# Wide DMA transposes, an earlier quantised input, dummy transposes at the start, and four attention tiles turned by DMA

## Chip, cores and metric

One Trainium2 chip (trn2), one of its cores. The metric is the device time of one execution in microseconds (us), smaller being better; a version's time is the median of its runs. Engines are named TensorE (PE in the rows; PEld is its weight load), VectorE (DVE), ScalarE (ACT), GpSimd (POOL) and SyncE (SP). "SPq" and "ACTq" are the queues from which SyncE and ScalarE issue transfers.

## The reference

One gated layer over `x` of 4 x 512 x 512 (2048 rows of 512, so 16 tiles of 128 rows):

```python
x = x + tanh(g_xattn) * xattn(layernorm(x), ctx)      # 16 heads against 64 context rows per batch entry
x = x + tanh(g_ffn)   * ffn(layernorm(x))
# xattn: q -> latent (w_kc_q) -> scores with rope'd context -> softmax -> context -> w_kc_kv -> Wo
# ffn:   silu(bit_linear(x, gate)) * bit_linear(x, val) -> bit_linear(., out), hidden 2048
# bit_linear: rows of x rounded to integers of -128..127 by their own maximum,
#             weights clipped and rounded to -1, 0, 1 times the mean of their absolute values
```

## The kernel before, in words

All work is ordered by hand: each engine has one program, and semaphores tie them.

**Opening.** Weights of the attention side arrive in head pairs j = 0 to 7 (`wckv`, `wkr`, `wcq`, `wqr`; SP issues them at L254 to L258, in groups given by `FIRST`). Ahead of them SP issues the context `kv` (L250) and the sine table (L251); ScalarE's queue issues the cosine table, `wckv` and `wkr` of group 0 (L459 to L462). TensorE waits for the identity matrix (`s_const`, L679), turns `wcq` of j = 0 (`turn_cq`, L704), turns the rotated context (L740), and then goes through j = 0 to 7 (L688, L693, L704, L716, L723, L734). VectorE takes maxima. Then the score weights `GA` (L775, L505, L1043) and the value weights `VA` (L806, L533, L1057) are made, each as a high and a low f16 part.

**Attention over 16 tiles.** In step t (`attend`) TensorE does scores of tile t in two halves (L830, 12 matmuls each, into banks B01), between them the turn of the next normalised tile (L791), then turns the probabilities of tile t - 1 (`turn_prob`, L844: 8 f32 transposes into bank B23) and last multiplies the probabilities of tile t - 2 by the values (`mix`, L855, 24 matmuls). Scores of tile t + 1 wait until VectorE has subtracted the maxima of tile t (L1173, `a_sub`). VectorE's step is: add the result of tile t - 3 (L1102), maxima (L1152), subtraction (L1173), low part of tile t - 1 (`prob_low`, L1088), `clip` (L1096), sums (L1180), reciprocal, `clip`. ScalarE: high part of tile t - 1 (`prob_high`, L553), exponential (L613), normalised tile (L577), and for the ternary weights the absolute sums (L559, t < 12) and the roundings `tern` (L566, L571, t >= 4). GpSimd multiplies by the reciprocal sums (L398, `a_prob`).

**Ternary weights.** Units of 128 x 1024 are loaded, clipped, rounded and turned by two DMA transposes of 128 x 512 each (`turn_unit`, L290). SP issues everything in one order: in step t the load of a unit, the turn of the unit before it, the loads for the sums of step t + 1.

**Change-over.** Steps 14 and 15 hold more: the biases (`bias_part` on ScalarE, L591 and L593; `bias_rest` on VectorE, L1198), and statistics, normalisation, row maximum and rounding of feed-forward tile 0 (`x_stats`; `x_norm`, L1123 to L1135, at the end of step 14), its cast to integers on ScalarE (`x_integers`, L584, at the head of step 15) and inverse scales on GpSimd (`inverse_rows`, L412 and L416). SP turns the last two units (t = 15, L322), and only then xq(0) (`turn_xq`): one transpose of 128 x 512 (L346) and one of the 128 columns `rcol` (L348). TensorE does `mix(14)` (L950), `turn_prob(15)`, waits for xq(0), starts the first two gate products (L955), does `mix(15)` (L956), and goes on to the 16 feed-forward tiles once the sums of all tiles are added (`a_x1`).

**Feed-forward.** For each tile TensorE does bias rows (L908), gate and value products (L916, 32 matmuls of 512 columns) and the output projection of the tile two back (L938, 16 matmuls, whose turned hidden rows come from four DMA transposes of 128 x 512, L332). The last tile's hidden rows are rounded on VectorE and ScalarE (L1273, L1277, L648), turned, projected, added and stored.

```python
wgT, wvT = ga16[:, :, :, 0, :], ga16[:, :, :, 1, :]           # L109, moving operand of L916: 512 adjacent columns
mm = pe.matmul(bank, xqT[:, s, m, :], w[:, c // 2, m, 512 * (c % 2):512 * (c % 2) + 512], ...)
```

Of the kernel before, what the change touches and what calls it, by code (L numbers as in the profile page):

```python
# [29 lines left out]
P = 128  # L30
# [19 lines left out]
MAXIMA = 2 * NJ + 4  # L50
FIRST = (0, 1, 2, 3, 4, 6, 8)
# [4 lines left out]
MATS = (GATE, OUT, VAL)  # L56


def build(nc, x, ctx_kv, g_x, g_f, Wq, Wcq, Wckv, Wqr, Wkr, Wo, gw, gb, vw, vb, ow, ob, cos_t, sin_t, out):
    ctx = ExitStack()  # L60
    with ctx:
# [38 lines left out]
        probT = raf[:, 2048:4096].bitcast(F16).rearrange("p (s t j n) -> p s t j n", s=2, t=2, j=NJ)  # L100
        unit_s = raf[:, 4096:6144].rearrange("p (s n) -> p s n", s=2)
# [7 lines left out]
        wgT, wvT = ga16[:, :, :, 0, :], ga16[:, :, :, 1, :]  # L109
# [11 lines left out]
        xq = raf[:, 4224:4736].bitcast(BF16).rearrange("p (s n) -> p s n", s=2)  # L121
        xqT = raf[:, 4736:5376].bitcast(BF16).rearrange("p (s m n) -> p s m n", s=2, m=DM + 1)
        rcol = raf[:, 4096:4224].bitcast(BF16).rearrange("p (s g k) -> p s g k", s=2, g=4)
# [83 lines left out]
        l_t = [sem(f"l_t{i}") for i in range(2)]  # L207

# [25 lines left out]

        def v_bank(j, f):

            return (B4B5 if j >= NJ - 2 else B01, B23)[f]
# [11 lines left out]
        def _(sp):  # L249
            sp.dma_start(kv_sb, ctx_v).then_inc(l_kv, 16)  # L250
            sp.dma_start(sin_sb, sin_t[0:P]).then_inc(l_kv, 16)  # L251
            for i in range(NL):
# [4 lines left out]
                sp.dma_start(wcq_sb[:, h, :], Wcq[h].rearrange("h k q -> k h q")).then_inc(l_wcq[i], 16)  # L257
                sp.dma_start(wqr_sb[:, h], Wqr[h].rearrange("h (p c) r -> p h c r", c=3)).then_inc(l_wqr[i], 16)  # L258
# [23 lines left out]
            def turn_unit(m, i, s, q):  # L282

                for a in range(2):
                    if m == OUT:
                        dst = w2T[:, 8 * i + 4 * a:8 * i + 4 * a + 4, bass.ds(P * (2 * q + s), P)]
                    else:
                        col = 256 * (2 * s + i) + P * a
                        dst = (wgT, wvT)[m][:, q, :, col:col + P]
                    sp.dma_start_transpose(out=dst, in_=ternary[:, i, 512 * a:512 * a + 512]).then_inc(l_t[i], 16)  # L290
# [11 lines left out]

            load_sums(0)
            for t in range(NT):
                if t >= TB:
                    for i in range(2):
                        if t > TB:
                            sp.wait_ge(u_tern, 2 * (t - TB) + i - 1)
                        load_unit(unit_p, MATS[t // TB - 1], i, t % 2, t % TB // 2, l_up)
                        if t > TB:  # L310
                            turn_terns(t - 1, i)
                if t + 1 < NM * TB:
                    load_sums(t + 1)
                if t == NM * TB - 1:
# [5 lines left out]
            for i in range(2):  # L320
# [1068 lines left out]
```

## Time and profile before

| | us |
|---|---|
| median of 3 runs | 500.56 (499.61 to 502.32) |
| profiled execution, its own time | 502.13 |
| its span, first to last instruction | 500.3 |
| TensorE busy | 474.5 (95%) |
| VectorE busy | 381.1 (76%) |
| ScalarE busy | 302.3 (60%) |
| GpSimd busy | 123.4 (25%) |
| granted TensorE clock, mean of the span | 0.993 |

The profile is one execution. Busy time of TensorE has modelled ends. The chain of waits is followed back from the last instruction; a timeline row gives start, length, engine, line, operation, output and input, the count merged into the row, and in brackets the idle time ahead of it with what ended it. The time of the execution is 1.83 us over its span, and 1.57 us over the median of the runs.

### The profile page before, as it was taken

What the parts mean: (1) busy time and instruction counts of PE and PEld (TensorE: products, weight loads), DVE (VectorE), ACT (ScalarE), POOL (GpSimd) and SP (SyncE); (2) the same over time, 40 slices, a digit from 0 to 9 for tenths busy, and PEclk for the clock granted to TensorE, in tenths of its full rate; (3) what the DMA queues carried; (4) which work ended last, traced back from release to release, by engine and by line L of the source; (5) the groups of instructions that cost most, each with busy time, mean ns of one, the idle gap of its engine ahead of it and who ended that gap; (6) DMA issues with size and microseconds to landing.
All of it is one profiled execution on the core that took longest, in us unless ns stands there. A gap on an engine that the chain in (4) does not pass through costs nothing.

```text
span 500.3 us, 7321 instructions
## 1 busy us (share of the span) xinstructions
PE 474.5 (95%) x2424; PEld 237.5 (47%) x2424; DVE 381.1 (76%) x734; ACT 302.3 (60%) x433; POOL 123.4 (25%) x183
## 2 busy tenths in 40 slices
PE   4997999999899999999999985999999999999995
PEld 2775884433455555555555432344444444444442
DVE  1378777667867777777876992799999989988782
ACT  2664997646845888888768561346545555455440
POOL 0000000002222333222222321232454443333510
PEclk9999999999999999999999997999999999999999
DMA  8996000057534788798968453023443433333333
GB/s 255 338 394 254 0 1 1 0 194 292 186 107 148 211 211 223 221 236 214 181 137 137 93 95 68 12 58 68 95 89 76 103 83 77 86 86 86 93 80 105
DMA packets 100510, 67.52 MB, mean 135 GB/s; under 512 B 76288, under 2 KB 82944, under 8 KB 99968
## 3 DMA queue, kind: packets, MB, share of 16 engines
q1 hardware_dynamic: 99792, 66.87, 50.4%
q8 instruction: 17, 0.28, 0.3%
q10 hardware_dynamic: 688, 0.26, 0.2%
q14 instruction: 13, 0.11, 0.1%
HBM read 45.61 MB, written 4.19 MB: 100 GB/s over the span
## 4 chain that ended last, share of the span: by engine, by line
PE 80%; DVE 9%; ACT 4%; DMA 3%; SPq 2%; issue 1%; POOL 0%; DVEq 0%; ACTq 0%
PE B L916 23%; PE B L830 13%; PE B L855 13%; PE B L938 9%; PE B L775 5%; PE B L806 5%; PE B L908 2%; PE B L844 2%; PE B L760 1%; PE B L704 1%; PE B L791 1%; PE B L723 1%; PE B L716 1%; SPq L290 1%; DVE RA L1173 1%
## 5 line engine op out<-in xcount | busy, mean ns | idle before, releaser
L916 PE MATMUL B<-GA,RA 128*128 128x512 bf16 x512 | 117.9, 384 | 5.6 <-DMA RA<-RA 5.6
L830 PE MATMUL B<-GA,RA 128*128 128x512 f16 x384 | 88.0, 379 | 1.1 <-DVE RA L1173 1.1
L855 PE MATMUL B<-VA,RA 128*128 128x512 f16 x384 | 86.6, 383 | 1.4 <-DVE RA L1088 1.4
L916 PEld LDWEIGHTS B<-GA,RA 128*128 128x128 bf16 x512 | 47.7, 98 | 66.7 <-issue 8.9
L653 ACT ACTIVATE GA<-B,unscale 128x512 f32<-128x512 f32 x64 | 43.1, 686 | 46.1 <-PE B L916 31.1
L938 PE MATMUL B<-VA 128*128 128x512 bf16 x256 | 60.0, 379 | 2.2 <-DMA VA<-VA 2.2
L855 PEld LDWEIGHTS B<-VA,RA 128*128 128x128 f16 x384 | 37.8, 99 | 45.0 <-issue 4.0
L830 PEld LDWEIGHTS B<-GA,RA 128*128 128x128 f16 x384 | 37.2, 98 | 45.8 <-issue 4.6
L1242 DVE SCALAR_TENSOR_TENSOR VA<-B,unscale,GA 128x512 f32<-128x512 f32 x64 | 47.0, 748 | 13.2 <-PE B L916 10.7
L398 POOL TENSOR_TENSOR RA<-RA,rsum 128x1024 f32<-128x1024 f32 x16 | 36.3, 2270 | 81.2 <-DVE rsum L1184 81.2
L938 PEld LDWEIGHTS B<-VA 128*128 128x128 bf16 x256 | 24.9, 98 | 32.9 <-DVE XA L1290 2.0
L1152 DVE TENSOR_REDUCE smax<-B 128x8 f32<-128x512 f32 x32 | 22.0, 689 | 22.8 <-PE B L830 22.8
L1248 DVE TENSOR_REDUCE hm<-VA 128x1 f32<-128x1024 f32 x31 | 37.7, 1216 | 0.5
L648 ACT ACTIVATE VA<-VA 128x1024 bf16<-128x1024 f32 x31 | 31.0, 1050 | 11.0 <-DVE VA L1273 11.0
L775 PE MATMUL B<-RA,VA 128*128 128x256 f32 x128 | 29.5, 386 | 2.0 <-DVE GA L1043 1.4
L806 PE MATMUL B<-RA 128*64 128x512 f32 x128 | 30.2, 602 | 0.0
L566 ACT ACTIVATE RA<-RA,gam 128x1024 f32<-128x1024 f32 x24 | 27.6, 1148 | 4.1 <-DVE RA L1096 1.7
L1057 DVE SCALAR_TENSOR_TENSOR VA<-B,scl,VA 128x1024 f16<-128x1024 f32 x16 | 20.5, 1283 | 12.2 <-ACT VA L533 12.2
L384 POOL TENSOR_TENSOR rs<-ve,mhalf 128x1 f32<-128x1 f32 x16 | 8.8, 551 | 79.8 <-DVE ve L1071 79.8
L639 ACT ACTIVATE GA<-B,ah 128x512 f32<-128x512 f32 x13 | 8.9, 686 | 32.1 <-POOL XA L433 29.4
L1043 DVE SCALAR_TENSOR_TENSOR GA<-B,scl,GA 128x512 f16<-128x512 f32 x32 | 22.3, 746 | 7.8 <-ACT GA L505 7.7
L613 ACT ACTIVATE RA<-RA,scl 128x1024 f32<-128x1024 f32 x16 | 18.4, 1148 | 15.9 <-DVE RA L1173 15.9
(128 smaller groups left out, 705.6 us busy)
## 6 DMA issues: line engine op xcount, KB each, us to landing
RA<-L_ffn_gate_w SPq DMA_DIRECT2D x16, 512.0 KB, 4.4
RA<-L_ffn_out_w SPq DMA_DIRECT2D x16, 512.0 KB, 4.2
RA<-L_ffn_val_w SPq DMA_DIRECT2D x16, 512.0 KB, 4.6
VA<-L_xattn_Wq SPq DMA_DIRECT2D x4, 1024.0 KB, 11.6
XA<-L_xattn_Wo SPq DMA_DIRECT2D x4, 1024.0 KB, 13.8
XA<-x SPq DMA_DIRECT2D x4, 1024.0 KB, 9.0
out<-XA SPq DMA_DIRECT2D x16, 256.0 KB, 2.2
VA<-L_xattn_w_kc_q SPq DMA_DIRECT2D x4, 384.0 KB, 5.9
```

Source lines behind the costliest of these rows:

```text
L398: pool.tensor_tensor(p, p, rsum[:, s, :].unsqueeze(2).to_broadcast((P, H, L)), ALU.mult).then_inc(a_prob, 1)
L566: act.activation(unit_p[:, i, :], unit_p[:, i, :], ACT.Copy, bias=ROUND, scale=gam[:, 2, m:m + 1])\
L648: act.activation(hq[:, s, half], hid[:, s, half], ACT.Copy, bias=-ROUND).then_inc(f_hq, 1)
L653: act.activation(gate[:, 2 * s + c // 2, 512 * (c % 2):512 * (c % 2) + 512], B01[:, c % 2, :], ACT.Silu, scale=unscale[:, s, 0:1]).then_in ...
L775: mm = pe.matmul((B01, B23)[h % 2][:, mm_, m * BL:(m + 1) * BL], wq_sb[:, h, d0:d0 + P], T_sb[:, h, :], start=True, stop=True)
L806: mm = pe.matmul(v_bank(j, f)[64 * e:64 * e + 64, b % 2, :], W_sb[:, 2 * j + e, b * L:(b + 1) * L], woT[(2 * j + e) % 6], start=True, stop ...
L830: mm = pe.matmul(B01[:, half, :], xnT[:, s, xp, m, :], GA[:, gp, m, b, 512 * half:512 * half + 512], start=(n == 0), stop=(n == 3 * DM - 1))
L855: mm = pe.matmul(B45[s][:, :], probT[:, s, pp, j, :], VA[:, b, vp, j, :], start=(j == 0 and n == 0), stop=(j == NJ - 1 and n == 2))
L916: mm = pe.matmul(bank, xqT[:, s, m, :], w[:, c // 2, m, 512 * (c % 2):512 * (c % 2) + 512], start=(first and m == 0), stop=(not first and ...
L938: mm = pe.matmul((B7, B6)[s][:, :], hqT[:, s, c, :], w2T[:, c, :], start=(c == 0), stop=(c == HC - 1))
L1242: dve.scalar_tensor_tensor(out=hid[:, s, 512 * c:512 * c + 512], in0=bank, scalar=unscale[:, s, 1:2], in1=gate[:, 2 * s + c // 2, 512 * (c ...
L1248: dve.tensor_reduce(hm[:, s, q:q + 1], hid[:, s, 1024 * q:1024 * q + 1024], X, ALU.max, apply_absolute_value=True).then_inc(f_hm, 1)
```

## The change

- The opening: `kv` and sine go from SP's queue to ScalarE's; `wckv` of group 0 goes from ScalarE's queue to SP's, behind `wcq`. TensorE makes 12 f32 transposes of the identity before its first work.
- All DMA transposes of 128 x 512 pairs become one of 128 x 1024 (units of ternary weights, hidden rows); xq and `rcol` become neighbours and are turned in one transpose of 128 x 640. The gate and value weights lie in another order, so that the moving operand of L916 is 4 runs of 128 columns.
- Tiles 2, 3, 12 and 13: ScalarE casts the probabilities from SBUF, VectorE makes the low part from SBUF, and two DMA transposes of 128 x 1024 replace the 8 on TensorE. Their buffers are unused parts of RA and GA.
- `x_norm(0)` goes from the end of step 14 to step 15 behind `prob_low(14)`; the cast of xq(0) behind the exponential of tile 15; the second `bias_rest` behind step 15; SP turns xq(0) ahead of the last two units; `prob_high(15)` and `prob_low(15)` go ahead of xq(1).

```diff
+WARM = 12
+TURNED = (2, 3, 12, 13)
+        parts = raf[:, 6144:8192].bitcast(F16).rearrange("p (s k n) -> p s k n", s=2, k=2)
-        wgT, wvT = ga16[:, :, :, 0, :], ga16[:, :, :, 1, :]
+        wgT, wvT = [ga16[:, :, :, b, :].rearrange("p t u (a m n) -> p t u a m n", a=2, m=DM) for b in range(2)]
+        def prob_parts(t):
+            if t < TB - 1:
+                return parts[:, t % 2]
+            return GA[:, 1, 0:2, 0, :] if t < TB else GA[:, 1, 2 * (t % 2):2 * (t % 2) + 2, 2, :]
...
-            sp.dma_start(kv_sb, ctx_v).then_inc(l_kv, 16)
-            sp.dma_start(sin_sb, sin_t[0:P]).then_inc(l_kv, 16)
...
+                if i == 0:
+                    sp.dma_start(wckv_sb[:, h, :], Wckv[h].rearrange("h k d -> k h d")).then_inc(l_wckv[i], 16)
...
-                for a in range(2):
-                    if m == OUT:
-                        dst = w2T[:, 8 * i + 4 * a:8 * i + 4 * a + 4, bass.ds(P * (2 * q + s), P)]
...
+                if m == OUT:
+                    dst = w2T[:, 8 * i:8 * i + 8, P * (2 * q + s):P * (2 * q + s) + P]
+                else:
+                    dst = ga16[:, q, 2 * s + i, m, :].rearrange("p (c n) -> p c n", n=P)
+                sp.dma_start_transpose(out=dst, in_=ternary[:, i, :]).then_inc(l_t[i], 16)
...
+            def turn_parts(t):
+                sp.wait_ge(a_pTl, 2 * t + 2)
+                if t >= 2:
+                    sp.wait_ge(a_pv, t - 1)
+                for k in range(2):
+                    sp.dma_start_transpose(out=probT[:, t % 2, k], in_=prob_parts(t)[:, k, :]).then_inc(l_p[t % 2], 16)
...
+                        else:
+                            sp.wait_ge(l_p[i], 32 * turned_count(TB - 2 - i))
...
+                if t - 1 in TURNED:
+                    turn_parts(t - 1)
...
-            for i in range(2):
-                sp.wait_ge(u_tern, 2 * (NT - TB) - 1 + i)
-                turn_terns(NT - 1, i)
...
-                    for k in range(2 * q, 2 * q + 2):
-                        sp.dma_start_transpose(out=hqT[:, s, 4 * k:4 * k + 4, :], in_=hq[:, s, 512 * k:512 * k + 512])\
-                          .then_inc(l_hT[s][q], 16)
+                    sp.dma_start_transpose(out=hqT[:, s, 8 * q:8 * q + 8, :], in_=hq[:, s, 1024 * q:1024 * q + 1024])\
+                      .then_inc(l_hT[s][q], 16)
...
-                sp.dma_start_transpose(out=xqT[:, s, 0:DM, :], in_=xq[:, s, :]).then_inc(l_xT[s], 16)
                 sp.wait_ge(f_r, 5 * t + 5)
-                sp.dma_start_transpose(out=xqT[:, s, DM:DM + 1, :], in_=rcol[:, s].rearrange("p g k -> p (g k)"))\
-                  .then_inc(l_xT[s], 16)
+                sp.dma_start_transpose(out=xqT[:, s, :, :], in_=xqr[:, s, :]).then_inc(l_xT[s], 16)
             turn_xq(0, 0)
-            sp.wait_ge(a_pT, 2 * NT - 2)
+            for i in range(2):
+                sp.wait_ge(u_tern, 2 * (NT - TB) - 1 + i)
+                turn_terns(NT - 1, i)
+            sp.wait_ge(a_pT, half_turns(NT - 1))
...
+            act.dma_start(kv_sb, ctx_v).then_inc(l_kv, 16)
+            act.dma_start(sin_sb, sin_t[0:P]).then_inc(l_kv, 16)
             act.dma_start(cos_sb, cos_t[0:P]).then_inc(l_cos, 16)
-            act.dma_start(wckv_sb[:, h, :], Wckv[h].rearrange("h k d -> k h d")).then_inc(l_wckv[0], 16)
...
             def prob_high(t, s):
+                if t in TURNED:
+                    act.wait_ge(a_prob, t + 1)
+                    act.activation(prob_parts(t)[:, 0, :], prob[:, s, :], ACT.Copy).then_inc(a_pTh, 2)
+                    return
...
-                if t == NT - 1:
-                    x_integers(0, 0, 0)
-                elif t:
+                if 0 < t < NT - 1:
                     x_high(t + 1, 1 - s)
...
+                if t == NT - 1:
+                    x_integers(0, 0, 0)
...
             act.activation(spare_act[:, :], ones[:, 0:1], ACT.Silu)
+            prob_high(NT - 1, 1)
             x_integers(1, 1, 0)
-            prob_high(NT - 1, 1)
...
+            for _ in range(WARM):
+                pe.transpose(B01[:, 0, CQ:CQ + P], ident[:, :], ident[:, :])
             turn_cq(0)
...
-                pe.wait_ge(a_pTl, 2 * t + 2)
+                if t in TURNED:
+                    pe.wait_ge(l_p[s], 32 * turned_count(t))
+                else:
+                    pe.wait_ge(a_pTl, 2 * t + 2)
...
+                elif t - 1 not in TURNED:
                     turn_prob(t - 1, 1 - s)
...
-                    mm = pe.matmul(bank, xqT[:, s, m, :], w[:, c // 2, m, 512 * (c % 2):512 * (c % 2) + 512],
+                    mm = pe.matmul(bank, xqT[:, s, m, :], w[:, c // 2, 2 * (c % 2):2 * (c % 2) + 2, :, m, :],
...
             def prob_low(t, s):
+                if t in TURNED:
+                    dve.wait_ge(a_pTh, 2 * t + 2)
+                    dve.tensor_tensor(prob_parts(t)[:, 1, :], prob[:, s, :], prob_parts(t)[:, 0, :], ALU.subtract).then_inc(a_pTl, 2)
+                    return
...
-                if t >= NT - 2:
-                    bias_rest(t - NT + 2)
+                if t == NT - 2:
+                    bias_rest(0)
...
                 if t:
                     prob_low(t - 1, 1 - s)
+                if t == NT - 1:
+                    dve.wait_ge(a_xT, NT)
+                    for part in range(5):
+                        x_norm(0, 0, part)
...
-                if t == NT - 2:
-                    dve.wait_ge(a_xT, NT)
-                    for part in range(5):
-                        x_norm(0, 0, part)
-                    x_unscale(0, 0)
...
-            for part in range(4):
+            x_unscale(0, 0)
+            add(NT - 3, 1)
+            bias_rest(1)
+            prob_low(NT - 1, 1)
+            for part in range(5):
                 x_norm(1, 1, part)
-            add(NT - 3, 1)
-            x_norm(1, 1, 4)
             for part in range(3):
                 x_stats(2, 0, part)
-            prob_low(NT - 1, 1)
```

## Rows read from the trace of the kernel before

**Rows 1.** The page's chain that ended last, shares by engine.

```profile
PE 80%; DVE 9%; ACT 4%; DMA 3%; SPq 2%; issue 1%; POOL 0%; DVEq 0%; ACTq 0%
```

**Rows 2.** Timeline of the opening: start us, us, engine, line, operation.

```profile
0.72 0.46 SPq L250 DMA_DIRECT2D VA<-ctx  x1
1.74 0.44 SPq L257 DMA_DIRECT2D VA<-L_xattn_w_kc_q  x1
1.96 0.29 POOL L376 CAST identb<-ident 128x128 bf16<-128x128 f32 x1
...
6.69 1.52 PE L704 MATMUL B<-ident,VA 128*128 128x128 f32 x6 [6.69 <-DMA VA<-L_xattn_w_kc_q]
...
12.39 1.49 PE L704 MATMUL B<-ident,VA 128*128 128x128 f32 x6
...
16.36 0.84 PE L704 MATMUL B<-ident,VA 128*128 128x128 f32 x6
```

**Rows 3.** Source view of L257: issue of `wcq` to landing, six transfers.

```profile
DMA to landing us min/median/max: 4.8/6.1/7.7
```

**Rows 4.** Chain in order of time, step 4: start us, us, what.

```profile
157.28 0.87 PE B L844 x8
158.15 5.18 PE B L855 x24
```

**Rows 5.** Timeline of steps 14 and 15.

```profile
278.53 1.23 DVE L1173 TENSOR_TENSOR RA<-B,smax 128x1024 f32<-128x1024 f32 x1
...
280.22 5.34 PE L830 MATMUL B<-GA,RA 128*128 128x512 f16 x24
...
283.37 2.39 POOL L398 TENSOR_TENSOR RA<-RA,rsum 128x1024 f32<-128x1024 f32 x1 [4.85 <-DVE rsum L1184]
283.93 2.13 DVE L1123 TENSOR_SCALAR RA<-XA,mv,rs 128x512 f32<-128x512 f32 x1
...
286.25 1.04 ACT L593 ACTIVATE VA<-VA 128x1024 bf16<-128x1024 f32 x1
...
287.19 0.53 DVE L1135 TENSOR_SCALAR RA<-RA,am 128x512 f32<-128x512 f32 x1
```

**Rows 6.** The page's costliest groups, the maxima L1152.

```profile
L1152 DVE TENSOR_REDUCE smax<-B 128x8 f32<-128x512 f32 x32 | 22.0, 689 | 22.8 <-PE B L830 22.8
```

**Rows 7.** Timeline of step 15 and behind it, VectorE.

```profile
290.94 1.22 DVE L1173 TENSOR_TENSOR RA<-B,smax 128x1024 f32<-128x1024 f32 x1
...
301.79 1.29 DVE L1088 TENSOR_TENSOR RA<-B,RA 128x512 f16<-128x512 f32 x2 [0.17 <-ACT RA L553]
```

**Rows 8.** Chain in order of time, change-over to the feed-forward.

```profile
301.60 1.26 SPq L346
...
305.35 3.59 PE B L916 x8
308.95 6.30 PE B L855 x24
```

**Rows 9.** Windows view, 306 to 308 us; the last three columns are PEclk, DMA share, GB/s.

```profile
306.00:308.00 2.00, 2.00 (x6) 0.70 (x5) 0.00 (x0) 0.00 (x0) 0.00 (x0) 0.50 0.85 179
```

**Rows 10.** Source views of L346 (128 x 512) and L348 (128 x 128): ns min/median/max.

```profile
L346 SPq DMA_TRANSPOSE RA<-RA x16: 1194/1224/1265, 301.6 to 465.7; - x16
...
L348 SPq DMA_TRANSPOSE RA<-RA x16: 1230/1232/1934, 302.9 to 467.0; - x16
```

**Rows 11.** Timeline of SP's queue at the end.

```profile
488.61 5.12 SPq L332 DMA_TRANSPOSE VA<-VA  x4
```

**Rows 12.** Chain in order of time, the end.

```profile
492.46 2.53 DMA VA<-VA
495.04 1.92 PE B L938 x8
```

**Rows 13.** Source views of L704 and L844, weight loads: ns min/median/max.

```profile
L704 PEld LDWEIGHTS B<-ident,VA x48: 193/197/230, 6.7 to 36.7; 128*128 128x128 f32 x48
...
L844 PEld LDWEIGHTS B<-ident,RA x128: 138/140/143, 125.7 to 299.3; 128*128 128x128 f32 x128
```

More of the change, by code:

```diff
@@ L120, in build @@
         tob = raf[:, 512:1024]
-        xq = raf[:, 4224:4736].bitcast(BF16).rearrange("p (s n) -> p s n", s=2)
+        xqr = raf[:, 4096:4736].bitcast(BF16).rearrange("p (s n) -> p s n", s=2)
+        xq = xqr[:, :, 0:D]
         xqT = raf[:, 4736:5376].bitcast(BF16).rearrange("p (s m n) -> p s m n", s=2, m=DM + 1)
-        rcol = raf[:, 4096:4224].bitcast(BF16).rearrange("p (s g k) -> p s g k", s=2, g=4)
+        rcol = xqr[:, :, D:D + P].rearrange("p s (g k) -> p s g k", g=4)
         xm = xn
@@ L207, in build @@
         l_t = [sem(f"l_t{i}") for i in range(2)]
+        l_p = [sem(f"l_p{i}") for i in range(2)]
         f_st, f_mv, f_ve, f_rs, f_xm, f_am = (sem(n) for n in ("f_st", "f_mv", "f_ve", "f_rs", "f_xm", "f_am"))
@@ L233, in young, with turned_count, half_turns @@
             return not isinstance(t, int) or t < n
+        def turned_count(t):
+            return len([k for k in TURNED if k <= t and k % 2 == t % 2])
+        def half_turns(t):
+            return 2 * len([k for k in range(t + 1) if k not in TURNED])
+        def prob_parts(t):
+            if t < TB - 1:
+                return parts[:, t % 2]
+            return GA[:, 1, 0:2, 0, :] if t < TB else GA[:, 1, 2 * (t % 2):2 * (t % 2) + 2, 2, :]
         def v_bank(j, f):
@@ L408, in inverse_rows @@
                 if old(t, 2):
-                    pool.wait_ge(l_xT[s], 32 * i)
+                    pool.wait_ge(l_xT[s], 16 * i)
                 for k in range(3):
@@ L547, in prob_high @@
             def prob_high(t, s):
+                if t in TURNED:
+                    act.wait_ge(a_prob, t + 1)
+                    if t == 2 and 0 in TURNED:
+                        act.wait_ge(l_p[s], 32)
+                    act.activation(prob_parts(t)[:, 0, :], prob[:, s, :], ACT.Copy).then_inc(a_pTh, 2)
+                    return
                 for i in range(2):
-                    act.wait_ge(a_pT, 2 * t + i + 1)
+                    act.wait_ge(a_pT, half_turns(t) + i - 1)
                     if old(t, 2) and i == 0:
@@ L876, in attend @@
                 scores(t, s, b, 1)
-                if t:
+                if t == 0:
+                    values(NJ - 1, 0)
+                elif t - 1 not in TURNED:
                     turn_prob(t - 1, 1 - s)
-                else:
-                    values(NJ - 1, 0)
                 if t >= 2:
@@ L894, in bias_rows @@
                 if h == 0:
-                    pe.wait_ge(l_xT[s], 32 * (i + 1))
+                    pe.wait_ge(l_xT[s], 16 * (i + 1))
                 if first:
@@ L935, in project @@
                         pe.wait_ge(f_x3, 1)
[L936 removed]
+                pe.wait_ge(l_hT[s][q], 16 * (i + 1))
                 for c in range(8 * q, 8 * q + 8):
@@ L951, in _ @@
             turn_prob(NT - 1, 1)
-            pe.wait_ge(l_xT[0], 32)
+            pe.wait_ge(l_xT[0], 16)
             pe.wait_ge(a_sub, NT)
@@ L957, in _ @@
             for i in range(2):
-                pe.wait_ge(l_t[i], 32 * (NT - TB))
+                pe.wait_ge(l_t[i], 16 * (NT - TB))
             for t in range(4):
@@ L1170, in attend @@
                 dve.wait_ge(a_max, 2 * t + 2)
-                if t >= 2:
-                    dve.wait_ge(a_pT, 2 * t - 2)
+                if t >= 2 and t - 2 not in TURNED:
+                    dve.wait_ge(a_pT, half_turns(t - 2))
                 dve.tensor_tensor(p, B01[:, :, :].rearrange("p q (h l) -> p (q h) l", l=L),
```

15 lines of the change are left out of this document (5 added, 10 removed).

## The prediction, made before the changed kernel ran

> **What bounds the kernel now.** I read the page's chain that ended last first: 80% of it is TensorE [rows 1]. So what TensorE doesn't do any more is gained where it is back to back, and what it waits for is the rest. The waits view puts nearly all of its waiting into three places: the opening, where it waits for `wcq`; the change-over from attention to feed-forward, where it waits for xq(0); and the end, where it waits for the last turned hidden rows. In between, in steps 3 to 13, the chain is an unbroken run of scores, turn (0.87 us) and values (5.18 us) [rows 4]: the other engines only have to keep up. I take the change at these places.
>
> **1. The opening.** `wcq` is issued at 1.74, third on SP's queue [rows 2], and the first transfer takes the least of the landing times, 4.8 us [rows 3]; TensorE starts at 6.69. With `kv` and sine gone from ahead of it, it is issued at 0.72, the slot that `kv` has: 1.02 us earlier. The two go to ScalarE's queue, which delays the cosine table by two issues of 0.46 us [rows 2]; the rotation is needed only after the first turn of `wcq`, so that costs nothing; if it came late, TensorE would wait at L740 for what the delay exceeds the cover by, below 0.9 us. Everything up to the attention follows TensorE and shifts with it. Gain 1.0 (bounds 0.5 and 1.2).
>
> The 12 dummies: the identity is ready at 2.25 [rows 2]. Six transposes take 1.5 us at the pace of the opening, so 12 take some 2.6 to 3.0 us and are over by about 5.2, ahead of the new landing near 5.5: they delay nothing. Do they raise the clock earlier? The durations show TensorE at the low one of its two levels (1.2 of 2.4 GHz) at the start: six transposes take 1.52 us at 6.69, still 1.49 at 12.39, and 0.84 at 16.36 [rows 2]. The stretch from 6.69 to 13.88 can shrink by half at most, 3.6 us, and by nothing if the clock rises when it did. I take 1.0: the second set of six (0.65) and half as much just before it. The weights of j = 1 are issued half a microsecond earlier and TensorE takes them at 12.39, so they can follow a shift of 2.
> The Trainium skill says in "TensorE: Matmul & The Clock Gate", Part 4: PE-mode transpose, that transposes do not count as TensorE activity in the way matmuls do, so that the full clock isn't granted for them. By it the 12 dummies would raise nothing; the trace agrees so far as the clock is still low at 12.39 after the twelve transposes that lie ahead of it, though matmuls stand between them.
>
> **2. Turned tiles 2 and 3.** Each saves TensorE 8 transposes, 0.87 us [rows 4], in steps 3 and 4, where nothing else holds it. The casts are of the same size: ScalarE's 1024 columns from SBUF against twice 512 from the bank, VectorE's likewise (1.29 for the pair [rows 7]; I take 1.3 for the one wide form, which no row shows). The data is late by two issues and a landing, about 5 us behind the low part, while `mix` of that tile comes a whole step (over 11 us) later: covered. SP is blocked meanwhile in front of the next unit load, which has the same slack. Gain 1.7 (bounds 0 and 1.8).
>
> **3. Tiles 12 and 13 and the change-over.** I lay the new order out in the time of the trace before.
> In step 14 VectorE, held by ScalarE's bias casts, ends the subtraction at 278.53 + 1.23 = 279.8, and the scores of tile 15 start at 280.2 [rows 5]. TensorE is 1.7 us earlier without turns 12 and 13, but the subtraction isn't: only 0.4 of it is kept here. Scores run 279.8 to 285.0. Turn 14 needs the probabilities that GpSimd ends at 283.37 + 2.39 = 285.8 [rows 5]: over at 286.6. `mix(13)` needs the DMAs of tile 13: low part done about 281, two issues of 1.25, the second landing 2.5 to 3.8 behind its issue, so 284.8 to 286.1: in time, by little. `mix(13)` and `mix(14)` at 5.18 [rows 4] run to 297.0. For `mix(14)` the low part of 14 is due at 291.8: ScalarE's last bias cast ends at 287.3 [rows 5], cast and subtraction bring it to 289.
> Turn 15 needs the probabilities of tile 15. Subtraction 15 starts after the second maximum (0.69 [rows 6]), at 286.2 with VectorE's queueing; from a subtraction's start to the ready probabilities the trace has 285.8 - 278.5 = 7.2 [rows 5]. New in that path are `x_norm(0)` and the later cast of tile 14. `x_norm(0)` takes 3.8 us in rows 5 (283.93 to 287.72), of which its first part has 2.13 beside GpSimd's product, where a like operation has 0.53 [rows 5]; it now runs apart from the product, so 2.2. The cast adds 0.6. Sum 296.2, under the 297.0: turn 15 ends at 297.9.
> xq(0): `x_norm(0)` over at 291.4, cast and inverse scales by 292.2, one issue, landed by 295 to 296, ahead of 297.9. So the two products follow at the full clock, 8 matmuls of 0.22 (5.18 over 24), to 299.7. Before they started at 305.35 after the wait, and took 3.59 us at half pace, as did part of `mix(15)`, 6.30 against 5.18 [rows 4, 8]: the granted clock was 0.50 there [rows 9], after TensorE had sat idle for over 5 us. In the new order no idle time of that length is left, so that penalty of about 2.9 us goes too.
> `mix(15)` needs the low part of 15. Before, it is done 12.1 us after the start of subtraction 15 (290.94 to 303.08 [rows 7]), a stretch with ScalarE's two rounds of `tern`, its table load, the cast of xq(1) (0.6) and then the casts of 15. Now the cast of xq(1) stands behind, and `x_norm(0)` and the later cast of 14 stand in it: 286.2 + 12.1 - 0.6 + 2.2 + 0.6 = 300.5. That is the new last wait, 0.8 us. `mix(15)` ends at 305.7; before, at 308.95 + 6.30 = 315.25 [rows 8]. Gain 9.6, with turns 12 and 13 in it. SP's moved turns of the last units are issued by about 297, behind xq(0), and land by 301: needed only after `mix(15)`. Bounds: 10.4 without the last wait, 6.5 if `x_norm(0)` costs 3.8 again and ScalarE's queue adds as much.
>
> **4. Width.** A transpose of 128 columns holds the queue for 1232 ns, one of 512 for 1224 [rows 10]: the cost is that of the instruction, not of the columns. I take 1.25 for 1024 too, and 3.1 to the landing. Bounds: 1.2 and 2.5 for the issue (twice the narrow one), 2.5 and 3.8 for the landing. In the feed-forward TensorE waits for no transpose before the end, so fewer instructions on SP's queue are worth nothing there. At the end four of them start at 488.61 [rows 11], the last at 492.46 with 2.53 to landing, and TensorE starts its last 8 matmuls at 495.04 [rows 12]. New: issues at 488.6 and 489.9, landings 491.7 and 493.0, first 8 matmuls to 493.5, the last 8 behind them. Gain 1.5 (bounds 0 and 2.0).
>
> **5. The moving operand of L916** in four runs of 128 columns: taken at nothing, as a run is still adjacent columns. No row shows it; the bound above is in the last rival. A gain has no reason.
>
> **Sum:** 2.0 + 1.7 + 9.6 + 1.5 = 14.8. The profiled execution, 502.1 with its time outside the span, would go to 487.3; it lies 1.57 over the median of the runs, which would go from 500.56 to 485.8. About 0.5% (2.5 us) is what can be told from no change here.
>
> **The rivals.**
> - *Dummies without effect on the clock.* For it: still low at 12.39. Against: 2.6 us more of work ahead of the rest can only bring the rise forward. It takes 1.0 off: 486.8. Chance 0.17.
> The rule above from the Trainium skill, "TensorE: Matmul & The Clock Gate", is this rival.
> - *A wide transpose costs as two narrow ones.* For it: no row is wider than 512. Against: 128 and 512 cost the same. Then the end gains nothing, and the DMAs of tile 13 hold `mix(13)` for 0.6: 487.9. Chance 0.15.
> - *A new wait at the change-over.* VectorE's `x_norm(0)` in front of the sums of tile 15, or ScalarE's terns and table load in front of its cast, hold the last turn and `mix(15)` by 2 to 3 us more; were TensorE to idle long again, the low clock would come back. For it: my margins there are 0.8 and -0.8 us. 488.3. Chance 0.15.
> - *Slower: the moving operand in four runs.* L916 has 512 matmuls on TensorE's unbroken chain. At 0.029 us more for each the 14.8 are gone; from 0.034 (14.8 + 2.5 over 512) it is slower by over 0.5%. For it: weight loads from columns three apart take 197 ns, from adjacent ones 140 [rows 13]; in that proportion 0.216 becomes 0.304 and the kernel 531. Against: those are single scattered elements, these are runs of 256 bytes. Chance 0.04.
>
> **How the numbers follow.** The forecast has 0.47, the rivals 0.17, 0.15, 0.15 and 0.04, and 0.02 stay for what I don't see. The upper bounds of the gains give 1.2 + 3.6 + 1.8 + 10.4 + 2.0 = 19.0, 481.6; all at once is unlikely, so the range begins at 482.2. It ends at 490.6: the third rival with the first on top, and 1.3 us for the spread of the runs. Faster by over 0.5%: 0.94; within: 0.02; slower: 0.04.
>
> **What would show it.** The first `wcq` turn at 5.6; the six transposes of j = 1 at 0.84 instead of 1.49; no L844 for four tiles and no wait of L855 for a DMA; L916's first eight matmuls in 1.8 us right behind turn 15; granted clock at 1.00 through the change-over; two L332 issues of 1.25 at the end; L916's mean unchanged outside the change-over. Wrong would be: a wait of L855 for a DMA, an idle stretch of more than 2 us ahead of L916, or a longer step per tile in the feed-forward.

## The result and the profile after

| | before | after |
|---|---|---|
| median of the runs, same chip | 501.44 us (499.61 to 502.57, 4 runs) | 489.3 us (487.04 to 489.67, 4 runs) |
| profiled execution, span | 502.13 us, 500.3 us | 489.67 us, 487.9 us |
| ratio | | 0.9752 [0.9707, 0.9797] |

The kernel is 12.1 us faster by the medians and 12.4 by the spans; forecast were 14.8. The part of the miss against 485.8 that isn't the gain's, 0.9 us, is that the kernel before came out at 501.44 here and not at the 500.56 that the sum was taken from.

The page of the changed kernel, the busy time and the chain by engine and by line:

```profile
PE 470.4 (96%) x2404; PEld 235.1 (48%) x2404; DVE 379.7 (78%) x730; ACT 301.8 (62%) x429; POOL 123.8 (25%) x183
...
PE 81%; DVE 8%; DMA 5%; ACT 4%; issue 2%; ACTq 0%; SPq 0%; POOL 0%; DVEq 0%
PE B L954 23%; PE B L893 13%; PE B L865 12%; PE B L976 11%; PE B L810 5%; PE B L841 4%; DMA RA<-L_ffn_gate_w 4%; PE B L946 2%; PE B L879 2%; PE B L795 1%; PE B L826 1%; PE B L756 1%; PE B L749 1%; PE B L737 1%; DMA VA<-rope_cos 1%
```

TensorE is busy 96% of the span. The lines have moved: scores L830 are now L865, turn L844 is L879, values L855 are L893, the products L916 are L954, the down product L938 is L976, `wcq`'s turn L704 is L737. One name is new in the chain: the cosine table's load, which my sum had at nothing.

What TensorE waits for (the waits view, PE; us in total, times, the longest):

```profile
...
PE B L865 <- DVE RA L1215: 2.3, 3, 1.2
PE B L879 <- DVE VA L1095: 1.5, 1, 1.5
...
PE B L775 <- DVE VA L1025: 1.3, 1, 1.3
```

The other waits of 0.6 us and more are also for VectorE, ScalarE or the identity. The wait for xq(0) is gone; for the hidden rows none is left in this trace, and one of 1.0 us in the second trace of this kernel, where it was 2.2 in all before. New are L775's for VectorE's rotation, and one more of the scores for a subtraction (the 1.20 below).

**The opening.** Timeline, 0 to 20 us:

```profile
1.77 0.46 ACTq L487 DMA_DIRECT2D VA<-rope_cos  x1
2.31 2.82 PE L771 MATMUL B<-ident 128*128 128x128 f32 x12 [2.31 <-POOL identb L402]
5.14 1.56 PE L737 MATMUL B<-ident,VA 128*128 128x128 f32 x6
7.02 0.43 DVE L1023 TENSOR_TENSOR VA<-VA 128x256 f32<-128x256 f32 x1 [0.53 <-DMA VA<-rope_cos]
7.96 0.44 PE L775 MATMUL B<-ident,VA 128*128 128x128 f32 x2 [1.27 <-DVE VA L1025]
8.91 0.70 PE L726 MATMUL B<-GA,VA 128*128 128x256 f32 x2 [0.30 <-DVE GA L1027]
10.69 1.06 PE L726 MATMUL B<-GA,VA 128*128 128x256 f32 x2
11.54 1.49 PE L737 MATMUL B<-ident,VA 128*128 128x128 f32 x6
```

`wcq` is turned at 5.14, even before the 5.6 forecast. But the cosine table, issued third on ScalarE's queue, lands at 7.0, and the turn of the rotated rows (L775) waits 1.27 us. Before, the same turn (L740) followed the first `wcq` turn without a wait:

```profile
8.00 0.63 PE L740 MATMUL B<-ident,VA 128*128 128x128 f32 x2
```

The first L726 pair takes 0.70 us (before 1.22), the second 1.06, and the second `wcq` turn still 1.49: the clock had risen and fell again. The windows of that stretch say so too (columns: us, then the busy us of PE, PEld, DVE, ACT and POOL, granted clock, DMA share, GB/s); the waits of L775 and L726 lie in the first of them and just ahead of it:

```profile
8.00:10.00 2.00, 1.32 (x6) 0.68 (x6) 0.42 (x1) 0.35 (x1) 0.00 (x0) 1.00 1.12 324
10.00:12.00 2.00, 1.70 (x7) 1.41 (x8) 0.00 (x0) 0.46 (x2) 0.00 (x0) 0.61 1.13 326
12.00:14.00 2.00, 2.00 (x17) 1.67 (x15) 0.00 (x0) 1.37 (x3) 0.00 (x0) 0.53 1.14 320
```

**The change-over.** Timeline, 277 to 306 us:

```profile
277.29 1.22 DVE L1215 TENSOR_TENSOR RA<-B,smax 128x1024 f32<-128x1024 f32 x1
278.66 5.34 PE L865 MATMUL B<-GA,RA 128*128 128x512 f16 x24 [1.20 <-DVE RA L1215]
284.53 1.09 PE L879 MATMUL B<-ident,RA 128*128 128x128 f32 x8 [0.52 <-POOL RA L424]
285.46 10.52 PE L893 MATMUL B<-VA,RA 128*128 128x512 f16 x48
291.37 1.20 SPq L372 DMA_TRANSPOSE RA<-RA  x1
295.82 1.04 PE L879 MATMUL B<-ident,RA 128*128 128x128 f32 x8
296.69 1.89 PE L954 MATMUL B<-GA,RA 128*128 128x512 bf16 x8
298.79 5.34 PE L893 MATMUL B<-VA,RA 128*128 128x512 f16 x24 [0.21 <-DVE RA L1130]
```

`mix(13)` and `mix(14)` follow without a gap, the first product takes 1.89 us and not the 3.59 of [rows 8], `mix(15)` starts 0.21 us late, where I had 0.8. The windows there have the full clock, where [rows 9] had half (columns as above):

```profile
298.00:300.00 2.00, 1.79 (x9) 0.70 (x8) 1.93 (x5) 0.00 (x0) 0.00 (x0) 1.00 0.38 120
300.00:302.00 2.00, 2.00 (x11) 0.87 (x9) 1.85 (x8) 0.63 (x1) 1.17 (x6) 1.00 0.00 0
```

**The end.** Timeline, 477 to 485 us:

```profile
477.51 2.62 SPq L357 DMA_TRANSPOSE VA<-VA  x2
479.97 0.75 DVE L1330 SCALAR_TENSOR_TENSOR XA<-B,ah,XA 128x512 f32<-128x512 f32 x1 [1.28 <-PE B L976]
480.87 3.61 PE L976 MATMUL B<-VA 128*128 128x512 bf16 x16 [1.03 <-DVE XA L1330]
```

Two issues of 1.3 us instead of four [rows 11]; a transpose of 1024 columns lands 3.2 us behind its issue (forecast 3.1). TensorE's last wait is for VectorE here, and for a landing (1.0 us) in the second trace.

To compare stretches across kernels I cut each chain at four places: A, to the first product behind the attention's scale; B, from there to a fixed row of scores in step 2 (131.16 in the trace before); C, from there to the start of `mix(15)`; D, to the end of the span. All starts are those of the chain.

```
                       A      B       C       D      span
before               49.22  81.94  177.79  191.35   500.3
changed              48.68  83.06  167.05  189.1    487.9
changed, second time 49.10  82.58  167.06  189.06   487.8
```

D of before holds 0.94 us of `mix(15)`'s low pace (6.30 against 5.36 by the chain), which belongs to the change-over. So the spans differ by 0.5 (opening), -1.1 (steps 0 to 2), 11.7 (change-over with tiles 2 and 3) and 1.3 (end); forecast were 2.0, 0, 11.3 and 1.5. Of the kernel before there is one trace only, so the differences of A and B, which vary from trace to trace, are the uncertain ones.

### The profile page after: what moved, and what is told of

The parts are those of the page before. It is cut to its first block, busy times and chain, and to the rows that moved or that the text cites. A ratio compares the mean times of both kernels' runs of the same rounds, so it can differ in the third digit from the quotient of the medians.

```text
span 487.9 us, 7210 instructions
## 1 busy us (share of the span) xinstructions
PE 470.4 (96%) x2404; PEld 235.1 (48%) x2404; DVE 379.7 (78%) x730; ACT 301.8 (62%) x429; POOL 123.8 (25%) x183
## 4 chain that ended last, share of the span: by engine, by line
PE 81%; DVE 8%; DMA 5%; ACT 4%; issue 2%; ACTq 0%; SPq 0%; POOL 0%; DVEq 0%
PE B L954 23%; PE B L893 13%; PE B L865 12%; PE B L976 11%; PE B L810 5%; PE B L841 4%; DMA RA<-L_ffn_gate_w 4%; PE B L946 2%; PE B L879 2%; PE B L795 1%; PE B L826 1%; PE B L756 1%; PE B L749 1%; PE B L737 1%; DMA VA<-rope_cos 1%
## 5 line engine op out<-in xcount | busy, mean ns | idle before, releaser
L954 PE MATMUL B<-GA,RA 128*128 128x512 bf16 x512 | 116.2, 380 | 0.0
L865 PE MATMUL B<-GA,RA 128*128 128x512 f16 x384 | 88.0, 379 | 2.3 <-DVE RA L1215 2.3
L893 PE MATMUL B<-VA,RA 128*128 128x512 f16 x384 | 85.3, 379 | 0.2 <-DVE RA L1130 0.2
L954 PEld LDWEIGHTS B<-GA,RA 128*128 128x128 bf16 x512 | 47.5, 98 | 59.9 <-issue 7.3
L976 PE MATMUL B<-VA 128*128 128x512 bf16 x256 | 59.8, 379 | 1.0 <-DVE XA L1330 1.0
L865 PEld LDWEIGHTS B<-GA,RA 128*128 128x128 f16 x384 | 37.1, 98 | 47.2 <-issue 6.2
L893 PEld LDWEIGHTS B<-VA,RA 128*128 128x128 f16 x384 | 37.5, 98 | 43.5 <-issue 0.7
L976 PEld LDWEIGHTS B<-VA 128*128 128x128 bf16 x256 | 25.0, 98 | 31.5 <-DVE XA L1330 1.5
## 6 DMA issues: line engine op xcount, KB each, us to landing
VA<-L_xattn_Wq SPq DMA_DIRECT2D x4, 1024.0 KB, 12.4
```

What stands on the lines that cost most here:

```text
L865: mm = pe.matmul(B01[:, half, :], xnT[:, s, xp, m, :], GA[:, gp, m, b, 512 * half:512 * half + 512], start=(n == 0), stop=(n == 3 * DM - 1))
L893: mm = pe.matmul(B45[s][:, :], probT[:, s, pp, j, :], VA[:, b, vp, j, :], start=(j == 0 and n == 0), stop=(j == NJ - 1 and n == 2))
L954: mm = pe.matmul(bank, xqT[:, s, m, :], w[:, c // 2, 2 * (c % 2):2 * (c % 2) + 2, :, m, :], start=(first and m == 0), stop=(not first and ...
L976: mm = pe.matmul((B7, B6)[s][:, :], hqT[:, s, c, :], w2T[:, c, :], start=(c == 0), stop=(c == HC - 1))
```

## The experiments

Each is the changed kernel with the edit shown, timed beside the kernel before. They ran on three chips: the changed kernel again, no dummies, xq(0)'s place and the order on one; the turned tiles, the narrow transposes and the early table on a second; the rest on a third. Medians of different chips are compared through their ratios to the kernel before.

**The changed kernel again.** No edit.

> The changed kernel once more, beside the three below on one chip, as their yardstick. Expected: ratio to the kernel before 0.975, as measured at first (0.9707 to 0.9797); in its trace the opening again ends 0.5 us earlier than before (first L810 behind the scale at about 48.7 us), the first feed-forward matmul row at about 305.

489.84 us (489.12 to 491.58, 6 runs), ratio 0.977 [0.9743, 0.9796]. C repeats within 0.01 us and D within 0.05; A and B vary by about half a microsecond. So C and D can be compared over single traces, and B cannot.

**No dummies.**

```
-WARM = 12
+WARM = 0
```

> The 12 dummy transposes of the opening are left out, all else is the changed kernel. Theory A (my reading of the changed trace: the dummies and the first work raise TensorE's clock for the operations between 8 and 10 us, then it falls again until 14 us): without them L775, L721 and L726 of j = 0 take the long forms again (0.63, 0.63 and about 1.2 us instead of 0.44, 0.38 and 0.70), and the value products behind the scale start 0.7 to 1.0 us later than in the changed kernel: 489.3 becomes about 490. Rival B (transposes raise nothing): the same durations and start within 0.1 us. Rival C (the dummies cost time, since the first turn of wcq waits for them): the first L737 starts earlier than 5.14 us and the whole is a little faster.

489.0 us (488.64 to 490.19), 0.9749 [0.9724, 0.9775]: no difference in time that can be told; beside it on the same chip the changed kernel had 489.84. The one trace has A = 49.83, but it is of the slowest of the five runs. Without dummies `wcq`'s turn starts at 4.64, 0.3 to 0.5 earlier, and L726's first pair is at 1.22 us. In seven traces with dummies and this opening (the changed kernel's two and the experiments on tiles, width and order) A was 48.36 to 49.60, 49.07 in the mean. By the traces the dummies bring some 0.75 us as the change stands, by the medians nothing: a gain in time is not shown.

The durations do show that they act on the clock. L775's two transposes take 0.44 us, the short form, in four of these seven traces, and 0.69 in the other three and without dummies; but by the second `wcq` turn all seven are back at 1.48 or 1.49.

**Tiles 12 and 13 turned by TensorE.**

```
-TURNED = (2, 3, 12, 13)
+TURNED = (2, 3)
```

> Only tiles 2 and 3 are turned by DMA, 12 and 13 go through TensorE. Theory: the wait of L865 for the subtraction of tile 14 (1.2 us) shrinks to nothing and takes up 1.2 of the 1.74 us, so 0.5 us slower than the changed kernel, which only the trace can show: mix(15) starts 0.5 us later against the scores of tile 13. Rival (in full): 1.7 us slower.

489.04 us, 0.9774 [0.9731, 0.9816]. C is 167.18: the two turned tiles are worth 0.12 us, where 0.5 was expected. The scores' wait of 1.20 is gone, as TensorE does two more turns in its place.

**All tiles turned by TensorE.**

```
-TURNED = (2, 3, 12, 13)
+TURNED = ()
```

> No tile is turned by DMA: TURNED is empty, tiles 2, 3, 12 and 13 go through TensorE again. Theory (tiles 2 and 3 are worth 0.87 us each, as steps 3 and 4 are an unbroken TensorE chain; tiles 12 and 13 are worth 0.5 together, as VectorE's subtraction of tile 14 holds the scores of tile 15 for 1.2 us in the changed trace): 2.2 us slower than the changed kernel. Rival (all four count in full): 3.5 us slower. Rival (what TensorE saves is lost elsewhere, by SP's blocking and later unit loads): no difference.

491.51 us, 0.9806 [0.9778, 0.9834]; C 168.91. Against the run above, tiles 2 and 3 are worth 168.91 - 167.18 = 1.73 us, both turns in full.

**Narrow transposes of the hidden rows.** Four of 512 columns a tile instead of two of 1024.

```
-sp.dma_start_transpose(out=hqT[:, s, 8 * q:8 * q + 8, :], in_=hq[:, s, 1024 * q:1024 * q + 1024])
+for k in range(2 * q, 2 * q + 2):
+    sp.dma_start_transpose(out=hqT[:, s, 4 * k:4 * k + 4, :], in_=hq[:, s, 512 * k:512 * k + 512])
```

> The hidden rows are turned by four transposes of 128 x 512 per tile again, units, xq and probabilities stay wide. Theory (the issue costs by instruction and only the last tile is exposed): the end is 1.3 us longer (from the start of the first L357 of the last tile to the last result: 8.6 against 7.3 us), the feed-forward steps in between are the same 5.61 us: 1.3 us slower than the changed kernel. Rival (the relieved queue helps the whole feed-forward): more than 2.5 us slower. Rival (not the queue, but the landing bounds the end): no difference.

491.57 us, 0.9809 [0.978, 0.9839]; C is unchanged (167.06), D 190.41, 1.35 longer than in the changed kernel's second trace. The chain at its end is the old one [rows 12], issue after issue (us from the start, us, what):

```profile
477.90 1.19 SPq L358
479.13 1.27 SPq L358
480.44 1.27 SPq L358
481.75 2.50 DMA VA<-VA
484.30 1.92 PE B L977 x8
```

Here three issues and a landing of 2.50 us stand ahead of the last 8 matmuls, 8.3 us from the first issue to the last matmul. In the changed kernel's second trace all 16 matmuls follow the first landing (3.23 us), 7.0 us in all. That difference is D's: the width pays at the very end, and nowhere else in the feed-forward.

**Only xq(0)'s place on SP's queue undone.**

```
-turn_xq(0, 0)
 for i in range(2):
     sp.wait_ge(u_tern, 2 * (NT - TB) - 1 + i)
     turn_terns(NT - 1, i)
+turn_xq(0, 0)
```

> Only SP's order is undone: the turns of the last two units stand ahead of xq(0) again; the rest of the changed kernel stays. Theory (the order of x_norm(0) and its cast does most, SP's place is the second half of it): xq(0) is then issued behind the last unit, whose rounding ends at 295.3 us, so at about 296.6, and lands at about 299.2 us. The two gate products start there instead of at 296.7, mix(15) at about 301.0 instead of 298.8: 2.2 us slower than the changed kernel, 0.979 to 0.980 of the kernel before. Rival (SP's place is the whole gain of the change-over): 8 us and more slower, with the low clock back. Rival (hidden anyway): no difference.

491.57 us, 0.982 [0.9788, 0.9851]. The timeline at the change-over:

```profile
298.09 1.90 PE L954 MATMUL B<-GA,RA 128*128 128x512 bf16 x8 [2.58 <-DMA RA<-RA]
299.83 5.34 PE L893 MATMUL B<-VA,RA 128*128 128x512 f16 x24
```

The wait for xq(0) is back with 2.58 us, and C is 169.59, 2.5 longer. The product still takes 1.90: after this wait the clock did not fall.

**The whole order undone.** SP's place as above, and VectorE's and ScalarE's order of before, with everything else of the change.

```
-if 0 < t < NT - 1:
+if t == NT - 1:
+    x_integers(0, 0, 0)
+elif t:
     x_high(t + 1, 1 - s)
...
-prob_high(NT - 1, 1)
 x_integers(1, 1, 0)
+prob_high(NT - 1, 1)
...
-if t == NT - 2:
-    bias_rest(0)
+if t >= NT - 2:
+    bias_rest(t - NT + 2)
...
+if t == NT - 2:
+    for part in range(5):
+        x_norm(0, 0, part)
+    x_unscale(0, 0)
```

> The whole new order of the change-over is undone: x_norm(0) at the end of step 14, its cast at the head of step 15, both bias steps in the loop, the last units ahead of xq(0), xq(1) ahead of the casts of tile 15. Wide transposes, the four turned tiles and the opening stay. Theory (the order is worth 9.6 us less what the wide transposes alone bring, which is three issues of 1.27 us, 3.8 us, in front of xq(0)): 5 to 7 us slower than the changed kernel, 494.5 to 496; TensorE waits for xq(0) some 2 to 3 us. Rival (width alone does it): within 1.5 us of the changed kernel. Rival (order alone does it): 9 us and more slower, 499.

496.2 us, 0.9893 [0.9857, 0.9929]; C 173.32. The timeline:

```profile
293.06 5.34 PE L893 MATMUL B<-VA,RA 128*128 128x512 f16 x24 [1.42 <-DVE RA L1130]
...
302.37 3.52 PE L954 MATMUL B<-GA,RA 128*128 128x512 bf16 x8 [3.10 <-DMA RA<-RA]
305.73 5.34 PE L893 MATMUL B<-VA,RA 128*128 128x512 f16 x24
```

The order is worth 173.32 - 167.05 = 6.3 us, SP's place 2.5 of it. After a wait of 3.10 us the product runs at the low pace (3.52 us, where 1.89 is the full one), after the 2.58 of the run before it did not (granted clock 0.57 in the 2 us from 302, against 1.00 from 298 there). Against the kernel before, 4.5 of C and 0.9 of `mix(15)` remain, 1.7 of them tiles 2 and 3; the other 3.7 come with the wide transposes and the one turn of xq(0) instead of two, and the wait that they shorten from 5.6 to 3.1. That split was not tried by itself.

**The cosine table early.** It takes the second place on SP's queue, and `wckv` of the first weights goes to ScalarE's, behind the sine.

```
                 if i == 0:
-                    sp.dma_start(wckv_sb[:, h, :], ...).then_inc(l_wckv[i], 16)
+                    sp.dma_start(cos_sb, cos_t[0:P]).then_inc(l_cos, 16)
...
             act.dma_start(sin_sb, sin_t[0:P]).then_inc(l_kv, 16)
-            act.dma_start(cos_sb, cos_t[0:P]).then_inc(l_cos, 16)
+            act.dma_start(wckv_sb[:, h, :], ...).then_inc(l_wckv[0], 16)
```

> In the opening the cosine table goes second on SP's queue (behind wcq) and wckv of group 0 third on ScalarE's queue. The changed trace shows the cosine table landing at 7.0 us, VectorE's rotation ending at 7.9 and TensorE waiting 1.3 us for it at L775. Theory: the table lands about half a microsecond earlier, the wait falls to 0.8 us and the products behind the scale start 0.5 us earlier than in the changed kernel (48.2 instead of 48.7). Rival (all the first transfers share the DMA engines, so order within half a microsecond moves nothing): no difference. Rival (wckv becomes late in its place): later by up to 0.5 us.

486.35 us (486.02 to 486.95), 0.9708 [0.9681, 0.9735]; A is 45.94, and B (82.42), C and D are as in the changed kernel. Timeline:

```profile
4.93 1.49 PE L737 MATMUL B<-ident,VA 128*128 128x128 f32 x6
6.57 0.69 PE L775 MATMUL B<-ident,VA 128*128 128x128 f32 x2 [0.16 <-DVE VA L1025]
7.77 0.70 PE L726 MATMUL B<-GA,VA 128*128 128x256 f32 x2
...
9.87 0.84 PE L737 MATMUL B<-ident,VA 128*128 128x128 f32 x6
```

The wait is 0.16 us, the clock rises during L721 (0.62 us) and stays up: this is the row "j = 1 at 0.84" by which the prediction was to be tested. Expected were 0.5 us; A is 3.2 shorter than in the changed kernel's second trace.

**The cosine table early, and no dummies.** The edit above with `WARM = 0`.

> The opening of the run before with the cosine table early (it measured 486.35, the changed kernel beside its neighbours 489.84), now without the 12 dummies. Theory A (the dummies bring the clock's rise forward, and only with no wait behind them does it stay high): without them L726 and L737 of j = 0 and 1 are long again (1.22 and 1.49 us), the clock rises at about 14 us, and the products behind the scale start 2 to 2.5 us later (48.2 against 45.94): 488.5. Rival B (transposes raise nothing, the gain is that of the table alone): within 0.3 us of 45.94, 486.4.

488.62 us (487.79 to 489.26), 0.9738 [0.9708, 0.9768]; A 49.22. The timeline:

```profile
6.62 0.69 PE L775 MATMUL B<-ident,VA 128*128 128x128 f32 x2 [0.55 <-DVE VA L1025]
7.83 1.22 PE L726 MATMUL B<-GA,VA 128*128 128x256 f32 x2
...
11.07 1.49 PE L737 MATMUL B<-ident,VA 128*128 128x128 f32 x6
12.49 1.55 PE L749 MATMUL B<-GA 128*64 128x128 f32 x12
13.97 1.89 PE L756 MATMUL B<-GA 128*128 128x256 f32 x4
```

L775 and the first L726 pair start within 0.06 us of the run above; the pair takes 1.22 us instead of 0.70, and the six transposes of j = 1 take 1.49 instead of 0.84. By one trace each (here again of the slowest run), the early table alone is worth 0.6 us of A (49.83 to 49.22), the dummies on top of it 3.3 (to 45.94). By the medians, of two chips, the dummies bring 2.3 us there (488.62 to 486.35), by the ratios 1.5; no run of the one reaches the other's (487.79 at least, 486.95 at most).

By these traces the early start alone brings nothing. L775 starts at 6.62 here and at 8.00 (L740) in the kernel before, yet A is 49.22 in both: before, the last two rows' counterparts took less, as the clock was up earlier in the work.

```profile
13.81 1.00 PE L716 MATMUL B<-GA 128*64 128x128 f32 x12
14.74 1.13 PE L723 MATMUL B<-GA 128*128 128x256 f32 x4
```

From the first transposes of j = 2 (the third L721) to the end of A it is 33.5 us in each of these traces, so A is settled between L775 and there:

```
                                   L775     j = 2   between    A
before (L740, L688; no dummies)    8.00     15.71    7.71    49.22
no dummies                         7.20     16.31    9.11    49.83
cosine early, no dummies           6.62     15.70    9.08    49.22
changed                            7.96     15.15    7.19    48.68
changed, second time               7.34     15.58    8.24    49.10
cosine early                       6.57     12.42    5.85    45.94
first sums early (below)           7.43     13.04    5.61    46.55
```

**The waits of the opening filled.** The early table, and 13 more dummies behind `wcq`'s first turn and around the first keys.

```
+                    dummies(2)
...
             turn_cq(0)
+            dummies(6)
...
+                    else:
+                        dummies(5)
```

> The cosine table early, and 13 more dummies in the gaps of the opening: 6 behind the first turn of wcq, 2 in keys(0), 5 behind it, into bank B7. Theory (what is low is only the stretch up to 7.8 us in the run with the table early, so there is little left to raise): the dummies at half pace delay L775 by up to 0.9 us: 0 to 1 us slower than 486.35. Rival (the rise comes earlier yet): L775 and L721 short (0.44 and 0.38), 0.5 us faster.

487.28 us, 0.9718 [0.9691, 0.9745]; A 46.93, 1.0 longer than with the early table alone; with the same filling the last run below has 46.17, so by 0.2 to 1.0 the filling is only more work.

**The first sums early.** ScalarE makes its first unit sums ahead of its first exponential, and SP loads x in parts around the first unit loads instead of ahead of them.

```
                 if t == 0:
+                    sums(0, 0)
...
-                if t == 0:
-                    sums(0, 0)
```

> Another place that the traces show: in steps 1 and 2 TensorE waits 1.5 and 0.8 us because ScalarE's absolute sums wait for weight units that stand behind 4 MB of x (13.8 us to landing in the changed trace, 13.0 in the one before, which is the 1.1 us by which the changed kernel fell back there). Here the first two units are loaded ahead of three of the four x loads, and ScalarE's first sums stand ahead of the first exponential. Theory: the waits of L879 and L865 in steps 1 and 2 go, 2 to 3 us faster than the changed kernel (487). Rival (x then comes late for step 2): a wait of VectorE for x, same or slower.

487.77 us (485.98 to 488.75), 0.9728 [0.9697, 0.9758]. The ratio's interval overlaps the changed kernel's, so a gain in time is not shown; 2 to 3 us were expected. B is 81.49, 0.5 to 1.6 shorter than the usual 82.0 to 83.1. The turn's wait (1.47 in the changed kernel) is gone, but the scores behind it now wait 1.14 us for VectorE's subtraction, where they waited 0.79. In this trace the opening has the changed kernel's order, with a wait of 1.02 us ahead of L775, and still A is 46.55, the clock having stayed up from 7.4 us on: what the dummies bring with a late table varies from run to run.

**Both together with the filling.**

> The changed kernel with the cosine table early, the filled gaps and the early sums together. Theory: the gains add, as the stretches follow one another on TensorE: 3 us of the opening and 2 to 3 us of steps 1 and 2: 483.5 to 485. Rival (the second is given back in the attention, where VectorE or a load bounds): 486.

486.02 us (484.97 to 486.28), 0.9688 [0.9658, 0.9718], A 46.17, B 81.46. The lowest median, though the interval of its ratio overlaps that of the early table alone; 483.5 to 485 were expected if the gains added. The early table with the early sums and without the filling, which should save some 0.2 us more by A, was not run.

## Why the prediction came out as it did

The direction and the main term were right, with the mechanism behind that term; the gain was 2.7 us smaller than forecast (12.1 against 14.8). By the spans 2.4 are missing: 1.5 in the opening, 1.1 in steps 0 to 2, 0.2 at the end, less 0.4 more than forecast at the change-over.

1. **Opening, 2.0 forecast, 0.5 measured: the step that failed.** The transfer did come sooner, by more than forecast (6.69 to 5.14). Two sentences built on it failed.
   - "So that costs nothing", said of the cosine table two issues further back. I had counted its delay in issues, 0.9 us at most, and its cover as ample. Its landing also grew: 64 KB from issue to landing took 2.3 us first on ScalarE's queue, 5.2 third on it, behind the 128 KB of `kv` and the sine table, with 512 KB of `wcq` and `wckv` ahead of it on SP's; 3.6 when it was second on SP's queue. So it came 4.0 us later (0.72 + 2.3 to 1.77 + 5.2), and L775 waited: it starts at 7.96 (7.34 in the second trace of this kernel, with a wait of 0.92) against 8.00 before, so more than half of what `wcq` gave is gone there.
   - "Everything up to the attention follows TensorE and shifts with it." It didn't, for here the clock's rise did not shift with the start. With the table early and no dummies L775 starts 1.4 us sooner than before, and A is the same 49.22; without dummies and with the late table it starts 0.8 sooner, and A is 49.83. The time from there to j = 2 grows from 7.7 to 9.1 us, as more of the same work runs at the low pace. So without dummies the earlier `wcq` was worth nothing by these single traces, with the table early or late.
2. **The dummies.** That they can bring the clock's rise forward was right, but with a late table it does not last: the clock is down again at the second `wcq` turn in seven traces of eight, and no gain in time is shown. With the early table they are worth 3.3 us by the traces (near my upper bound of 3.6), 1.5 to 2.3 by the runs. My term of 1.0 lies between the two by luck. "They delay nothing" was not quite so: the first turn of `wcq` starts 0.3 to 0.5 us earlier without them. That the wait for the table is what lets the clock fall again fits most traces, but in one (A = 46.55) it stayed up after a wait of 1.02 us, so the reason is open. The rival "dummies without effect on the clock" is refuted by the pair with and without them at an early table. "TensorE: Matmul & The Clock Gate" of the Trainium skill, Part 4: PE-mode transpose, has transposes not counting as activity for the full clock; here twelve float32 transposes of an identity, followed by six more, were all that ran before 6.6 us, and they made the difference between 1.22 and 0.70 us in L726. The measurement decides, for this form of transpose.
3. **Steps 0 to 2, 0 forecast, -1.1 measured.** I had them merely shift. In the changed kernel's trace the turn of tile 0 waits 1.47 us, where before it waited 0.38. But B was between 82.0 and 83.1, 82.4 in the mean, in eleven traces with the same code there, and of the kernel before there is a single trace with 81.94: whether the change costs something there is open.
4. **Tiles 2 and 3, 1.7 forecast, 1.73 measured.** Right, with the DMAs covered.
5. **Tiles 12 and 13, 0.4 forecast (within the 9.6 of the change-over), 0.12 measured.** The reason given was right: the subtraction holds the scores. In the changed kernel's chain there is no piece of TensorE between 261.5 and 298.8 us; VectorE and ScalarE alternate (here the last of it), so work taken off TensorE in that stretch is idle time won:

```profile
293.08 1.16 ACT RA L599
294.29 1.05 issue
295.34 1.28 ACT L663
...
296.84 0.49 ACT RA L586
297.96 0.69 DVE RA L1130
298.79 5.36 PE B L893 x24
```

6. **The change-over, 9.6 forecast with the last term in it, 10.0 measured** (11.7 less 1.7). The layout held: every start on TensorE from the scores of tile 15 to the products came within 0.2 us of it, allowing for the 1.25 us by which the subtraction of tile 14 ends sooner than before, and the wait ahead of `mix(15)` was 0.21 and not 0.8. The single worths of the wide transposes, the one turn of xq(0) and VectorE's order inside it were not separated. The rival "a new wait at the change-over" didn't come.
7. **The end, 1.5 forecast, 1.3 measured.** Issue 1.23 to 1.34 (1.25 taken), landing 3.2 (3.1). The rival "a wide transpose costs as two narrow ones" is refuted: 1.23 us for 1024 columns as for 512.
8. **The moving operand in four runs: nothing, as forecast.** L954's matmuls have a median of 379 ns from 330 to 470 us in the changed kernel, as L916's do before.

## What to carry to other kernels

A small table that is moved back on a queue can be late by more than the issues ahead of it: here its own time to landing grew from 2.3 to 5.2 us. That the bytes ahead of it did this is likely, but they were not varied alone. So ask for every moved transfer who first reads it and when. Work at the start that begins 1.4 us sooner need not end sooner, when the clock is still low: compare the durations of one repeated group before counting a shift as a gain. And before work is taken off the busiest engine, ask the chain of that very stretch: in this kernel, 96% busy, it ran for 37 us without TensorE.

## What was not expected of the hardware

- The granted clock in the record is not to be trusted at the start: in the second trace of the changed kernel it reads 1.00 in each window up to 14 us, while the six transposes at 11.78 take 1.49 us, and 0.85 at 16.24. So it does in the kernel before, with 1.49 us at 12.39; the first trace of the changed kernel does show the low clock there (0.61 and 0.53).
- After an idle stretch of 2.58 us the next product ran at the full pace (1.90 us), after one of 3.10 us at the low one (3.52 us); the two differ in what ran before as well.
- A transpose by DMA holds SP's queue for 1.2 to 1.3 us at 512 and 1024 columns alike (medians of 1.22 to 1.27 and 1.23), and lands after 2.5 and 3.2 us.
- One and the same opening gave A = 46.55 once and 48.4 to 49.6 in the seven other traces. The runs of the changed kernel also spread more (487.04 beside 489.2 to 489.7) than those with the early table (486.02 to 486.95), but the kernel before spreads as much without any dummies (499.61 beside 502.57), so this doesn't show the cause.
